# A small copy goes from SyncE's queue to ScalarE's, and large clears move to the middle of a step

### What is the reference?

```python
qf = jnp.concatenate([q_nope, rope(q_pe)], axis=-1)      # 16 heads of 32 + 64
kf = jnp.concatenate([k_nope, rope(k_pe)], axis=-1)
scores = jnp.einsum('bnhd,bmhd->bhnm', qf, kf) * scale
scores = jnp.where(mask[None, None], scores, jnp.finfo(scores.dtype).min)
probs = jax.nn.softmax(scores, axis=-1)
out = jnp.einsum('bhnm,bmhd->bnhd', probs, vf)[..., :V_DIM].reshape(b, n, h * V_DIM)
x = x + out @ Wo
```

### What does the change do?

The copy of negs into the slots is issued by ScalarE, which first waits for its own write of negs. SyncE keeps only the copies of the operands. The call background(n), which issues three to five clears (and in each of the last four steps also a load of 1 MB), moves from after the maxima to between the fourth and the fifth exponential of the same step.

```diff
@@ sync
-            def maxima(m):
-                sp.wait_ge(s_ts, pj.count["NEG", m])
-                first = (m % 2) * GROUP
-                sp.dma_start(QT[QROW:QROW + 1, first:first + GROUP, :], negs[:, :].unsqueeze(1)).then_inc(s_nr, 16)
-
             operands(0)
             operands(1)
-            maxima(0)
             for n in range(GROUPS):
                 if n + 2 < GROUPS:
                     sp.wait_ge(s_st, NF * (n + 1))
                     operands(n + 2)
-                if n + 1 < GROUPS:
-                    maxima(n + 1)
@@ scalar
                 a.activation(negs[:, :], ps[0:GROUP, :], ACT.Copy, scale=-1.0).then_inc(s_ts, 1)
+                first = (m % 2) * GROUP
+                act.wait_ge(s_ts, pj.count["NEG", m])
+                act.dma_start(QT[QROW:QROW + 1, first:first + GROUP, :], negs[:, :].unsqueeze(1)).then_inc(s_nr, 16)
@@ scalar, the step
                 exps(n, 3)
+                background(n)
                 exps(n, 4)
...
                 if m < GROUPS:
                     maxima(m)
-                background(n)
```

### What did one profiled run look like?

One profiled execution on the slowest core, in us unless ns is written; L12 is line 12 of the kernel. 1 busy time (PEld: TensorE's weight loads), 2 busy tenths in 40 slices (PEclk: granted clock), 3 DMA queues, 4 the chain that ended last, 5 costly groups with the idle time before them and its releaser, 6 DMA issues. The chain is left out here.

```text
span 1123.1 us, 14495 instructions
## 1 busy us (share of the span) xinstructions
PE 969.4 (86%) x3938; PEld 517.2 (46%) x3939; DVE 477.3 (42%) x1250; ACT 315.6 (28%) x596; POOL 377.0 (34%) x353
## 2 busy tenths in 40 slices
PE   4798998899989998999449999289888999999993
PEld 2344544454445444445238887243333444444441
DVE  4557555766667654566443322463652000000000
ACT  1133322323333322234133333123111232222321
POOL 1543334445533353445420000340352223232231
PEclk9898998999999998999769999689999999999997
DMA  7622354334423354443233342344475455555542
GB/s 290 151 50 70 73 104 85 71 69 83 83 62 58 70 126 88 106 108 107 70 103 122 113 139 112 85 122 140 152 272 186 101 92 88 98 83 96 90 78 38
DMA packets 50815, 118.94 MB, mean 106 GB/s; under 512 B 6161, under 2 KB 6161, under 8 KB 48977
## 3 DMA queue, kind: packets, MB, share of 16 engines
q1 hardware_dynamic: 28464, 64.10, 24.5%
q0 software_dynamic: 11216, 29.76, 12.4%
q10 hardware_dynamic: 11088, 24.52, 6.3%
HBM read 47.18 MB, written 50.07 MB: 87 GB/s over the span
## 5 line engine op out<-in xcount | busy, mean ns | idle before, releaser
L789 PE MATMUL scoresT<-QT,KT 97*128 97x128 f32 (+3 forms) x512 | 174.3, 449 | 23.2 <-DMA QT<-negs 23.2
L608 ACT ACTIVATE PT<-scoresT 128x512 f32<-128x512 f32 (+1 forms) x176 | 98.4, 559 | 186.8 <-PE scoresT L791 183.6
L1203 PE MATMUL c_H<-w,c_xT 128*128 x312 | 143.6, 603 | 2.0 <-issue 0.5
L465 DVE CUSTOM_DVE_ANT_0 maxima<-maxima,masked 128x128 f32<-128x128 f32 (+3 forms) x256 | 121.4, 506 | 53.3 <-PE maxima L766 51.9
L1258 DVE TENSOR_TENSOR c_a<-c_H,c_sil 128x256 f32<-128x256 f32 x51 | 21.6, 424 | 225.7 <-ACT c_sil L1239 225.7
L789 PEld LDWEIGHTS scoresT<-QT,KT 97*128 97x128 f32 x512 | 87.1, 194 | 64.0 <-issue 29.8
L1203 PE MATMUL c_Y<-w,c_aT 128*128 (+1 forms) x204 | 96.2, 594 | 1.8 <-ACT c_aT L1245 0.9
L766 PE MATMUL maxima<-KT,QT 96*128 96x128 f32 (+3 forms) x256 | 89.8, 404 | 2.4 <-DVE negmax L465 2.0
L1203 PEld LDWEIGHTS c_H<-w,c_xT 128*128 128x128 f32 x312 | 56.1, 189 | 65.1 <-issue 64.8
L278 POOL TENSOR_TENSOR rot<-rot 128x512 f32<-128x512 f32 x16 | 20.3, 1271 | 183.9 <-DVE rot L446 183.9
L1629 POOL DMA_INDIRECT out<-c_y,tokens_cur x39 | 61.3, 1573 | 39.1 <-POOL tokens_cur L1625 32.6
(11 more groups left out here) (229 smaller groups left out, 1559.0 us busy)
## 6 DMA issues: line engine op xcount, KB each, us to landing
xn<-xs_c SPq DMA_DIRECT2D x39, 288.0 KB, 3.6
xs_c<-pad ACTq DMA_DIRECT2D x36, 288.0 KB, 7.0
QT<-rot SPq DMA_DIRECT2D x32, 256.0 KB, 5.0
w<-in_w SPq DMA_DIRECT2D x8, 1024.0 KB, 5.0
xn<-xs_b SPq DMA_DIRECT2D x19, 256.0 KB, 2.7
ys_b<-xn ACTq DMA_DIRECT2D x19, 256.0 KB, 2.1
xs_b<-pad ACTq DMA_DIRECT2D x18, 256.0 KB, 7.2
w<-in_w SPq DMA_DIRECT2D x9, 512.0 KB, 3.6
```

The costliest lines, as they stand in the source:

```text
L465: last = v.tensor_tensor_reduce(out=part, in0=part, in1=masked[:, SEQ - w:], scale=1.0, scalar=LOWEST, op0=ALU.add, op1=ALU.max, accum_out ...
L608: a.activation(PT[j][:, heads[0]:heads[-1] + 1, :], ST[i % 2][:, 0:len(heads) * w].rearrange("p (h q) -> p h q", q=w), ACT.Exp).then_inc(s ...
L789: te.matmul(ps[:, x * w:(x + 1) * w], KT[0:QROW + 1, slot, j * P:(j + 1) * P], QT[0:QROW + 1, slot, j * P:], start=(x == 0), stop=False)
L1203: last = self.nc.tensor.matmul(out, l, r, start=(c == 0 and n == 0), stop=(c == chunks - 1 and n == len(terms) - 1))
```

### What were the times without the change?

| | before |
|---|---|
| median of 3 | 1118.45 us |
| profiled execution, its own time | 1124.84 us |
| its span | 1123.1 us |
| mean granted TensorE clock | 0.939 |
| PE busy | 969.4 us (86%) |
| DVE busy | 477.3 us (42%) |
| ACT busy | 315.6 us (28%) |
| POOL busy | 377.0 us (34%) |
| queue q1: packets, MB, share of 16 engines | 28464, 64.10, 24.5% |
| queue q10: packets, MB, share of 16 engines | 11088, 24.52, 6.3% |
| QT<-negs copies | 16 of 8.0 KB |
| xs_b<-pad clears by ScalarE | 18 of 256.0 KB |
| xs_c<-pad clears by ScalarE | 36 of 288.0 KB |

### Faster or slower?

The edit saved 1.5% of the run time.

The changed kernel takes 1100.57 us (median of four executions, 1099.17 to 1103.95); the kernel before took 1118.13 us on the same chip (1114.6 to 1118.49). The ratio is 0.9854 with a 95% interval of 0.9824 to 0.9884, so 17.6 us are gone. The forecast was 1098 us between 1089 and 1113.

The account below looks back on a forecast made before the run. TensorE was taken to bound the attention stage, idle at step heads until the negated maxima landed. Waits 20 plus clock 3 minus clears 3 gave about 20 us off 1118.45: 1098 us, between 1089 and 1113.

Parts of the forecast that it names:

- The term for the waits: Heads of attention steps: the small transfer lands before TensorE finishes the output products, removing 18 to 22 of 23.2 us idle.
- The step of it that failed: Head of a step: in ScalarE's queue, away from the operands, the transfer lands about 4.5 us after issue in most steps.
- The prediction read one step: Step shown: transfer issued at 304.44 us behind operand copies, beside three clears; TensorE starts at 312.94 after 4.05 us idle.
- The term for the clock: Score products behind the pauses: slow from lower clock, some 0.8 us in the step shown; perhaps 3 us gained in all.
- The term for the clears' new place: Before the fifth exponential: issuing clears delays ScalarE, nearly hidden by two score tiles; 2 to 3 us added in all.
- The case feared: Mid-step: three clears take 3.5 us, TensorE stops about 1.5 us per step, operands still delay; 1130 us, slower chance 0.07.
- The clears did not matter as the prediction had it: Head of the step shown: three 288 KB clears issued beside the small transfer; the change takes them out of its way.

### Why was the prediction right, and where it was wrong inside?

**The main cause.** The gain comes from the order in which copies are issued. In three of sixteen steps SyncE stood waiting for the shared key, issued its 512 KB, and only then issued the 8 KB of maxima that the next scores wait for. ScalarE issues them as soon as they are written, ahead of the 512 KB. With that order alone changed in these three steps, on SyncE and with the clears untouched, the kernel took 1111.4 us against 1125.3 us on its chip, a ratio of 0.9863 (0.9792 to 0.9934), beside 0.9854 (0.9824 to 0.9884) for the whole change. In the traces the three steps that follow became 11.3 us shorter by it, and 12.2 us by the whole change, of 15.5 us gained between the first and the last negation of the maxima.

**The time and the place were right.** The forecast was 1098 us between 1089 and 1113, by waits at the heads of steps that hold up TensorE; it is 1100.57 us, and the gain is at those heads. That the sum came out so near is in part luck, as the terms below missed in opposite directions: in the traces 8.9 us of waits and 7.8 us of clock less 1.4 us for the clears, where 20, 3 and 3 were forecast.

**The term for the waits was wrong.** The prediction took 18 to 22 of the 23.2 us of waiting away, since the transfer would leave the operands behind in its own queue and land in about 4.5 us. It took 8.9 us away. The step of it that failed is that another queue gets the transfer past copies issued earlier. At the head of step 4 TensorE started 8.31 us after the issue (172.63 to 180.94 us), where it was 8.37 us before (177.16 to 185.53 us), and for 6.9 us only packets of SyncE's queue were served. With SyncE holding the 512 KB back until the maxima had landed, and the rest as changed, the three waits of 3.9 us were 1.3 to 1.45 us. The prediction read one step, and it was one of the three whose wait did not change; the three that gave the gain had waits of about 2 us.

**The term for the clock was too small.** It was put at 3 us. In the three decisive steps TensorE's busy time fell from 26.5 to 24.5 us each, 5.9 us in all. Steps 4 and 9, whose waits did not change, gave another 1.9 us at a higher granted clock (0.95 for 0.90, 1.00 for 0.94); how much of that is the change's is not shown, as with the clears left in place step 4 was at 0.90 again, with the same wait. That is 7.8 us where 3 were forecast, and made up for nearly half of the missing waits. In the kernel before the clock fell to its lower level for some 3 us behind each of the waits of 2.08, 1.86 and 2.38 us; with those waits gone, or cut to 1 us by moving the clears alone, it stayed at 1.00. It is no fixed price of a wait, though: behind waits of 2.52 and 2.43 us of the same kernel, ahead of steps 13 and 14, it stayed at 1.00 too. The Trainium skill, page "TensorE: Matmul & The Clock Gate", section "Part 1: The HAM clock gate", says that the clock is set by how busy the array was lately; the three falls behind pauses agree with that.

**The term for the clears' new place was right in kind and smaller.** It was put at 2 to 3 us. Steps 0 to 2, with five clears ahead of the fifth exponential, are 0.46, 0.60 and 0.33 us longer, 1.4 us together; with three clears nothing shows. The case feared, clears that take 3.5 us to issue in mid-step and stop TensorE, did not come: three took 1.3 to 1.5 us.

**The clears did not matter as the prediction had it.** With the maxima issued by ScalarE and the clears left where they were, the ratio is 0.9864 (0.98 to 0.9927), and the waits are 14.4 us in five, as with the whole change (14.3 us). Moving the clears alone gives 0.9926 (0.9898 to 0.9953): in the kernel before they were large copies partly issued ahead of the small one, and cost about 1.1 us at five heads. In the three decisive steps that alone gives 8.3 of the 12.2 us, since the clock stays up with the shorter waits too. Issuing the maxima first covers that as well.

**What stays open.** The profiled executions differ by 20.9 us in span and the medians by 17.6 us. Some 5.4 us of the 20.9 lie before the first negation (1.9 us) and after the last (3.5 us). The profiled execution of before was one of the longer ones, 1124.84 us; how much of the 5.4 us is the change's was not tried. Why a wait of 2 us lowered the clock in three steps and one of 2.5 us did not in two others is not shown. Nor do the traces say where the order of issue is imposed, in the making of the descriptors or in the DMA engines.

### What carries over to other kernels?

Before giving an urgent small copy a queue of its own, list by time of issue what large copies stand ahead of it in every queue. Where they were there, another queue gained nothing here; what helped was to issue the small one first, or to hold the large one back until it had landed, which took another 11.8 us off the sixteen steps of the changed kernel in its trace. And read several instances of a recurring wait before costing it: here the longest ones stayed and the shorter ones held the gain.

### What did the runs show of the hardware that was not expected?

- A copy of 8 KB in one hardware queue had none of its packets served for 6.9 us, while 539 packets of the other were.
- A small wait can cost twice: with about 2.1 us of idle time ahead of a step gone, the step was 4.1 us shorter, since 132 products then took 24.5 instead of 26.5 us. But two steps of the same kernel with waits of 2.52 and 2.43 us lost no clock, and in one of them 132 products took 24.50 us.
- The same wait does not always cost the same clock. In the changed kernel steps 4, 8 and 12 began with waits of 3.87, 3.86 and 3.88 us, and the same 140 products then took 29.82, 29.83 and 30.51 us at granted clocks of 0.95, 0.95 and 0.90.
